# Counting the second edge lists of neighbouring node blocks into the stored count blocks of a graph-network kernel

## The chip, the cores and the metric

One core of one Trainium2 chip runs the whole program. The metric is the device time of one execution in microseconds (us), the median of several runs. Engines are named as in the profile: PE is the matrix engine (PEld its weight loads), DVE the vector engine, ACT the scalar engine, POOL the GpSimd engine, SP the sync engine, which here issues most DMAs.

## What is computed

Four graph layers run one after the other on 6250 nodes with 128 features and 106250 edges, each behind a layer norm and a ReLU and added to the residual. The change touches only the third:

```python
h = x @ W_pre + b_pre
src = edge_index[0]
dst = edge_index[1]
loop_mask = (src != dst).astype(h.dtype)[:, None]
for l in range(L):                      # L = 3
    msgs = h[src] * loop_mask
    agg = jax.ops.segment_sum(msgs, dst, num_segments=N)
    x_neigh = agg @ W_conv[l] + b_conv[l]
    h = jnp.concatenate([x_neigh, h], axis=-1) @ W_upd[l] + b_upd[l]
    h = jax.nn.relu(h)
```

The adjacency is the same in all three passes; only `h` changes.

## The kernel before, in words

The nodes are cut into 49 blocks of 128 (`BLKS`), and destination blocks are taken four at a time (`SPAN`), which gives 13 groups (`GRPS`): twelve wide ones of 512 columns, and a last narrow one with a single block, 128 columns. For a pair of a source block and a destination block the kernel makes a 128x128 matrix of edge counts. Two one-hot matrices, of the edges' source lanes and of their destination lanes, are built by DVE in one instruction for four destination blocks (L1849, output 128x1024 bf16), and PE multiplies them into `bs_c` (L1910, one 128-column matmul per destination block). ACT copies the counts as bf16 into the ring `kept`, which lies in `rings` (L1949). PE then adds state block times counts into `bs_a`. The state is held as three bf16 parts whose sum is the f32 value (`terms`: a slab in `slab_h` and two in `slab_ab`), so this takes three matmuls of 512 columns (L1894).

A list holds at most 128 edges. The pairs on the diagonal and beside it (`NEAR = (0, 1, -1)`) have a second list. Before the change these lists are **items of their own**: a group has `ITEMS` = 49 + 3 = 52 items, and item 49 + n holds, for each of the four destination blocks, the second list of its neighbour number n. In such an item the four destination blocks have different source blocks, so the sum can't be made 512 columns wide. It takes 4 x 3 matmuls of 128 columns (L1898).

`block_sums` is one unrolled loop over time steps `t` on each engine. In pass 1 (`t < once`, once = 13 x 52 = 676) each step builds one-hots, counts and sums. SP writes the counts to HBM in chunks of `KEEP` = 4 items (`adjacency`, L1988, 169 chunks of 512 KB). In passes 2 and 3 nothing is built: SP reads the chunks back (L1994, 338 loads), and PE only sums. The ring holds `AHEAD` = 6 chunks. Order and waits around the change:

- DVE builds the one-hots of step t into one of three buffers (`hot`, in `spare`) as soon as PE has counted step t - 3 (`built`).
- PE's order in a step of pass 1 is: count step t, then sum step t - 2 (`LAG`, `add_up`). It waits for `hot_ready` and, with two `bs_c` banks, for ACT's copy of step t - 2 (`counted`).
- SP loads a chunk into a ring slot once PE has summed the chunk that lay in it (`summed`, L1990). Before the very first load it waits until the last store has landed (L1993).
- Some steps after a group's last item (`ended(t, n)`) the group's update runs on the side: ACT takes the sum (L1957), PE multiplies it (L1922, L1923), ACT applies ReLU (L1962), PE turns it back (L1933), and ACT and DVE split it into the three parts (L1968, L1863, L1974, L1870). DVE's two pieces stand 16 and 20 steps after the group's last item.

## Time and profile before

| what | value |
|---|---|
| time, median of 3 runs | 6175.47 us (6167.67 to 6176.06) |
| the profiled execution's own time | 6182.98 us |
| its span in the trace | 6180.9 us |
| `block_sums`, first one-hots to last sum | 3309.7 to 4817.8 us |
| of it pass 1 (last count copied) | to 3918.2 us |
| of it passes 2 and 3 (first sum) | from 3924.9 us |
| granted clock of the core, mean | 0.942 of full |

A row of a timeline reads: start, duration, engine, line, operation, output and input, how many were merged (x4), and in brackets how long the engine sat idle before it and what it waited for. A matmul's own duration is longer than the distance to the next one, since matmuls are pipelined; the distance between starts is what a matmul costs in a stream.

### The profile page before, as it was taken

What the parts mean: (1) busy time and instruction counts of PE and PEld (TensorE: products, weight loads), DVE (VectorE), ACT (ScalarE), POOL (GpSimd) and SP (SyncE); (2) the same over time, 40 slices, a digit from 0 to 9 for tenths busy, and PEclk for the clock granted to TensorE, in tenths of its full rate; (3) what the DMA queues carried; (4) which work ended last, traced back from release to release, by engine and by line L of the source; (5) the groups of instructions that cost most, each with busy time, mean ns of one, the idle gap of its engine ahead of it and who ended that gap; (6) DMA issues with size and microseconds to landing.
All of it is one profiled execution on the core that took longest, in us unless ns stands there. A gap on an engine that the chain in (4) does not pass through costs nothing. (4 is left out here: it accounts for less than half of the span.)

```text
span 6180.9 us, 124456 instructions
## 1 busy us (share of the span) xinstructions
PE 4591.3 (74%) x31853; PEld 3611.3 (58%) x31854; DVE 3786.0 (61%) x12883; ACT 2797.8 (45%) x5826; POOL 2998.4 (49%) x3092
## 2 busy tenths in 40 slices
PE   0003677777773687777747999999999579999997
PEld 0002677777772677777744666444544467777776
DVE  8884666666666777767777777300000477777777
ACT  4001444444442344444436666200000278888887
POOL 3660777777773677777720000000000077777775
PEclk9999999999996899999978999999999899999998
DMA  1001222222242222222201333555655245555554
GB/s 36 1 2 45 50 54 54 54 54 54 54 49 45 44 53 53 54 53 53 54 18 79 144 144 142 198 192 191 218 188 191 89 129 148 146 148 147 147 148 129
DMA packets 347637, 594.95 MB, mean 96 GB/s; under 512 B 76767, under 2 KB 222128, under 8 KB 347216
## 3 DMA queue, kind: packets, MB, share of 16 engines
q1 hardware_dynamic: 237024, 348.44, 17.5%
q0 software_dynamic: 110192, 242.20, 16.7%
q14 instruction: 316, 2.59, 0.1%
q8 instruction: 105, 1.72, 0.1%
HBM read 483.72 MB, written 107.48 MB: 96 GB/s over the span
## 5 line engine op out<-in xcount | busy, mean ns | idle before, releaser
L1319 POOL DMA_INDIRECT rings<-tab,stage_idx x2720 | 2691.2, 989 | 849.1 <-issue 818.3
L1894 PE MATMUL bs_a<-rings,slab_ab 128*128 128x512 bf16 (+1 forms) x3822 | 1087.0, 369 | 0.0
L1304 POOL COPY stage_idx<-dst_idx 128x40 int32 (+1 forms) x44 | 17.6, 401 | 1811.7 <-POOLq L2006 1792.2
L1618 ACT ACTIVATE slab_ab<-a_x 128x512 f32<-128x512 f32 x460 | 274.7, 597 | 1356.4 <-PE a_x L1586 1321.5
L1584 PE MATMUL a_x<-quarter,rings 128*128 128x128 f32 x3680 | 859.6, 317 | 0.0
L1525 DVE SCALAR_TENSOR_TENSOR slab_acc<-slab_acc,slab_ab,a_o 128x129 f32 x1840 | 637.0, 346 | 348.1 <-PE a_o L1604 269.0
L1583 PE MATMUL a_x<-far_bf,slab_ab 128*128 128x128 bf16 x1840 | 417.7, 227 | 549.4 <-DVE slab_ab L1511 294.7
L1586 PE MATMUL a_x<-own,quarter 128*128 x3680 | 754.3, 289 | 0.0
L1894 PE MATMUL bs_a<-rings,slab_h 128*128 128x512 bf16 (+1 forms) x1911 | 699.8, 368 | 13.5 <-DMA rings<-adjacency 13.5
L1584 PEld LDWEIGHTS a_x<-quarter,rings 128*128 128x128 f32 x3680 | 596.0, 204 | 25.9
L1586 PEld LDWEIGHTS a_x<-own,quarter 128*128 128x128 f32 x3680 | 597.5, 204 | 0.1
L1627 ACT ACTIVATE slab_ab<-slab_ab 128x128 f32<-128x128 f32 x1840 | 582.9, 390 | 15.0 <-DVE slab_ab L1559 14.8
L1894 PEld LDWEIGHTS bs_a<-rings,slab_ab 128*128 128x128 bf16 x3822 | 369.4, 98 | 348.6 <-issue 10.6
L1583 PEld LDWEIGHTS a_x<-far_bf,slab_ab 128*128 128x128 bf16 x1840 | 189.5, 103 | 619.3 <-issue 490.6
L2200 PE MATMUL g_z<-w_edge,rings 128*128 128x256 f32 x1760 | 540.7, 389 | 0.3 <-ACT slab_h L2230 0.3
L1849 DVE TENSOR_TENSOR spare<-slab_ab,late 128x1024 bf16<-128x1024 bf16 x676 | 455.4, 690 | 120.0 <-PE bs_c L1910 117.8
L2202 PE MATMUL g_z<-slab_ab,slab_h 128*128 x1760 | 525.3, 380 | 0.0
L1604 PE MATMUL a_o<-rings,slab_ab 128*128 128x129 f32 x3680 | 494.7, 278 | 0.0
L1949 ACT ACTIVATE rings<-bs_c 128x512 bf16<-128x512 f32 (+1 forms) x676 | 387.0, 573 | 203.3 <-PE bs_c L1910 200.7
L1604 PEld LDWEIGHTS a_o<-rings,slab_ab 128*128 128x128 f32 x3680 | 458.4, 195 | 0.0
L1544 DVE CUSTOM_DVE_ANT_0 slab_ab<-a_x,slab_ab 128x128 f32<-128x128 f32 x1840 | 424.2, 285 | 20.3 <-ACT slab_ab L1618 16.0
L2173 DVE TENSOR_TENSOR slab_h<-g_z,rings 128x1024 f32<-128x1024 f32 x220 | 269.4, 1224 | 240.9 <-DMA rings<-tab,stage_idx 226.5
(415 smaller groups left out, 7916.1 us busy)
## 6 DMA issues: line engine op xcount, KB each, us to landing
rings<-adjacency SPq DMA_DIRECT2D x338, 512.0 KB
adjacency<-rings SPq DMA_DIRECT2D x169, 512.0 KB, 2.6
rings<-in_edge_t SPq DMA_DIRECT2D x880, 64.0 KB
rings<-tab,stage_idx POOLq DMA_INDIRECT x2720
tab<-rings SPq DMA_DIRECT2D x52, 131.0 KB, 2.3
tab<-rings SPq DMA_DIRECT2D x26, 256.0 KB, 2.1
grouped<-slab_acc POOLq DMA_INDIRECT x245, 2.1
out<-slab_x SPq DMA_DIRECT2D x1, 3072.0 KB
```

Source lines behind the costliest of these rows:

```text
L1319: pool.indirect_dma_start(out=place[:, slot, k, :], out_offset=None, in_=table, in_offset=bass.IndirectOffsetOnAxis(ap=stage_idx[:, half * ...
L1525: dve.scalar_tensor_tensor(acc, acc, decay[(rr - 4) % 5][:, k:k + 1], op[r][:, k, 0:D + 1], ALU.mult, ALU.add).then_inc(merged, 1)
L1544: last = dve.tensor_tensor_reduce(out=score[c][:, k, :], in0=xp[c][:, k, :], in1=score[c][:, k, :], scale=1.0, scalar=FLOOR, op0=ALU.add, ...
L1583: pe.matmul(xp[r][:, k, :], mask[r][:, k, :], far_bf[:], start=True, stop=False)
L1584: pe.matmul(xp[r][:, k, :], ring[:, rr, k, D + 1:D + 2].to_broadcast([P, P]), quarter[:], start=False, stop=False)
L1586: last = pe.matmul(xp[r][:, k, :], quarter[:], own[:, bass.ds(block_of[k], 1)].to_broadcast([P, P]), start=False, stop=True)
L1604: last = pe.matmul(op[c][:, k, 0:D + 1], prob_t[c][:, k, :], ring[:, (rr - 3) % ARING, k, 0:D + 1], start=True, stop=True)
L1627: act.activation(prob[c][:, k, :], score[c][:, k, :], ACT.Exp, bias=minus[c][:, k:k + 1], scale=1.0 - SLOPE)
L1849: dve.tensor_tensor(hot[t % 3], lanes, numbers.to_broadcast([P, 4, P, 2]), ALU.is_equal).then_inc(hot_ready, 1)
L1894: last = pe.matmul(ap[q % 2][:, 0:w], part[:, i * P:(i + 1) * P], counts[:, 0:w], start=(i == 0 and k == 0), stop=False)
L2200: pe.matmul(zp[c][:, k, :], ering[:, (r4 - 1) % RING, k, :], weights["edge"][:, :], start=True, stop=False)
L2202: last = pe.matmul(zp[c][:, k, :], hot_t[c][:, k, :], own_both[:, bass.ds(block_of[k], 1), :].rearrange("p b f -> p (b f)"), start=False, ...
```

## The change

The second lists are no longer items. The counts of both lists of a pair are added in PSUM, before ACT copies them, so that one count block holds all edges of the pair. `ITEMS` becomes 49, `once` 637. For the pairs on and beside the diagonal PE issues a second counting matmul onto the same 128 columns (L1924, `start=False`); the summing branch of L1898 is gone. The one-hots of a group's second lists are built by DVE in one go of three instructions (L1856), three items before the first near pair, into three new buffers at the ends of `slab_h`, `slab_b` and `slab_x`, and PE waits once per group for them (`near_ready`). The constant `lane2` moves from the end of `slab_b` into the weights of the first layer, which are no longer used then. As 637 is 91 x 7, a chunk becomes 7 items (`KEEP`, 896 KB) and the ring 3 chunks (`AHEAD`): 21 items in place of 24.

```diff
@@ -61,9 +61,9 @@
 SPAN = 4
 GRPS = -(-BLKS // SPAN)
 NEAR = (0, 1, -1)
-ITEMS = BLKS + len(NEAR)
-KEEP = 4
-AHEAD = 6
+ITEMS = BLKS
+KEEP = 7
+AHEAD = 3
 WINDOWS = 25 + len(NEAR)
 PASSES = 3
 NOBLOCK = 63 << 21
@@ -1707,7 +1707,7 @@
         narrow = lambda g: P if g == GRPS - 1 else SPAN * P
         state_t, agg_s = slab_acc[:, 0:BLKS * P], slab_acc[:, BLKS * P:BLKS * P + SPAN * P]
         remainder = slab_a[:, BLKS * P:BLKS * P + SPAN * P]
-        lane2 = slab_b[:, BLKS * P:BLKS * P + P].bitcast(BF16).rearrange("p (l e) -> p l e", e=2)
+        lane2 = weights["l0"][:, 0:P].bitcast(BF16).rearrange("p (l e) -> p l e", e=2)
 
         def terms(parity):
 
@@ -1814,7 +1814,8 @@
 
 
 
-            hot_ready, built, counted, summed = (sem(f"bs_{n}") for n in ("hot", "built", "counted", "summed"))
+            hot_ready, near_ready = sem("bs_hot"), sem("bs_near")
+            built, counted, summed = (sem(f"bs_{n}") for n in ("built", "counted", "summed"))
             taken, updated, relued, back = (sem(f"bs_{n}") for n in ("taken", "updated", "relued", "back"))
             high, left, middle, low = (sem(f"bs_{n}") for n in ("high", "left", "middle", "low"))
             stored, loaded = ([sem(f"bs_{n}{r}") for r in range(AHEAD)] for n in ("stored", "loaded"))
@@ -1822,7 +1823,11 @@
             chunks = once // KEEP
             LAG = 2
             span = lambda g: slice(g * SPAN * P, g * SPAN * P + narrow(g))
-            hot = [a[:, :].bitcast(BF16).rearrange("p (x l e) -> p x l e", x=4, e=2) for a in spare]
+            one_hots = lambda a: a.bitcast(BF16).rearrange("p (x l e) -> p x l e", x=4, e=2)
+            hot = [one_hots(a[:, :]) for a in spare]
+            hot_near = [one_hots(slab[:, BLKS * P:BLKS * P + SPAN * P]) for slab in (slab_h, slab_b, slab_x)]
+            first_near = lambda g: max(0, g * SPAN - 1)
+            last_near = lambda g: min(BLKS - 1, g * SPAN + SPAN)
             lanes = lane2.unsqueeze(1).to_broadcast([P, 4, P, 2])
             kept = rings[:, 0:AHEAD * KEEP * SPAN * P // 2].bitcast(BF16).rearrange("p (r f) -> p r f", f=SPAN * P)
 
@@ -1842,11 +1847,17 @@
                         for t in range(PASSES * once + 30):
                             if t < once:
                                 g, i = divmod(t, ITEMS)
+                                in_pairs = lambda a: a.rearrange("p (x e) -> p x e", e=2).unsqueeze(2).to_broadcast(
+                                    [P, 4, P, 2])
+                                if i == max(0, first_near(g) - 3):
+                                    if g:
+                                        dve.wait_ge(built, (g - 1) * ITEMS + last_near(g - 1) + 1)
+                                    for n in range(len(NEAR)):
+                                        dve.tensor_tensor(hot_near[n], lanes, in_pairs(near_numbers(g)[:, n, :]),
+                                                          ALU.is_equal).then_inc(near_ready, 1)
                                 if t >= 3:
                                     dve.wait_ge(built, t - 2)
-                                numbers = pair_numbers(g)[:, i, :] if i < BLKS else near_numbers(g)[:, i - BLKS, :]
-                                numbers = numbers.rearrange("p (x e) -> p x e", e=2).unsqueeze(2)
-                                dve.tensor_tensor(hot[t % 3], lanes, numbers.to_broadcast([P, 4, P, 2]),
+                                dve.tensor_tensor(hot[t % 3], lanes, in_pairs(pair_numbers(g)[:, i, :]),
                                                   ALU.is_equal).then_inc(hot_ready, 1)
                             q = ended(t, 16)
                             if q is not None:
@@ -1884,20 +1895,14 @@
                             else:
                                 chunk = t // KEEP - chunks
                                 pe.wait_ge(loaded[chunk % AHEAD], 16 * (chunk // AHEAD + 1))
-                                if g == 0 and i < BLKS and i % SPAN == 0:
+                                if g == 0 and i % SPAN == 0:
                                     pe.wait_ge(low, (n - 1) * GRPS + i // SPAN + 1)
                             if i == 0 and q >= 2:
                                 pe.wait_ge(taken, q - 1)
                             counts = kept[:, t % (AHEAD * KEEP), :]
                             for k, part in enumerate(terms(n % 2)):
-                                if i < BLKS:
-                                    last = pe.matmul(ap[q % 2][:, 0:w], part[:, i * P:(i + 1) * P], counts[:, 0:w],
-                                                     start=(i == 0 and k == 0), stop=False)
-                                for u in range(w // P if i >= BLKS else 0):
-                                    b = min(max(0, g * SPAN + u + NEAR[i - BLKS]), BLKS - 1)
-                                    last = pe.matmul(ap[q % 2][:, u * P:(u + 1) * P], part[:, b * P:(b + 1) * P],
-                                                     counts[:, u * P:(u + 1) * P], start=False,
-                                                     stop=(i == ITEMS - 1 and k == 2 and u == w // P - 1))
+                                last = pe.matmul(ap[q % 2][:, 0:w], part[:, i * P:(i + 1) * P], counts[:, 0:w],
+                                                 start=(i == 0 and k == 0), stop=(i == BLKS - 1 and k == 2))
                             last.then_inc(summed, 1)
 
                         for t in range(PASSES * once + 30):
@@ -1906,9 +1911,18 @@
                                 pe.wait_ge(hot_ready, t + 1)
                                 if t >= 2:
                                     pe.wait_ge(counted, t - 1)
+                                i = t % ITEMS
+                                if i == first_near(g):
+                                    pe.wait_ge(near_ready, (g + 1) * len(NEAR))
                                 for u in range(narrow(g) // P):
-                                    last = pe.matmul(cp[t % 2][:, u * P:(u + 1) * P], hot[t % 3][:, u // 2, :, u % 2],
-                                                     hot[t % 3][:, 2 + u // 2, :, u % 2], start=True, stop=True)
+                                    twice = i - (g * SPAN + u) in NEAR
+                                    to = cp[t % 2][:, u * P:(u + 1) * P]
+                                    last = pe.matmul(to, hot[t % 3][:, u // 2, :, u % 2],
+                                                     hot[t % 3][:, 2 + u // 2, :, u % 2], start=True, stop=not twice)
+                                    if twice:
+                                        second = hot_near[NEAR.index(i - (g * SPAN + u))]
+                                        last = pe.matmul(to, second[:, u // 2, :, u % 2],
+                                                         second[:, 2 + u // 2, :, u % 2], start=False, stop=True)
                                 last.then_inc(built, 1)
                             if LAG <= t < PASSES * once + LAG:
                                 add_up(t - LAG)
```

How this moves the instructions shows at three places. **PE, pass 1, the end of group 0.** Before, the three items of second lists follow the last source block (`bs_c` are counts, `bs_a` sums, `spare` the one-hots; each row with x8 is two parts of the state):

```order
L1910 MATMUL bs_c<-spare 128x128 x4
L1898 MATMUL bs_a<-rings,slab_h 128x128 x4
L1898 MATMUL bs_a<-rings,slab_ab 128x128 x8
L1910 MATMUL bs_c<-spare 128x128 x4
L1898 MATMUL bs_a<-rings,slab_h 128x128 x4
L1898 MATMUL bs_a<-rings,slab_ab 128x128 x8
L1910 MATMUL bs_c<-spare 128x128 x4
```

With the change there is no L1898, in any pass. What takes its place stands between the counts of the near source blocks, here the first two of group 1 (`slab_h`, `slab_ab` and `slab_x` are the new one-hot buffers):

```order
L1920 MATMUL bs_c<-spare 128x128
L1924 MATMUL bs_c<-slab_x 128x128
L1920 MATMUL bs_c<-spare 128x128 x3
L1904 MATMUL bs_a<-rings,slab_h 128x512
L1904 MATMUL bs_a<-rings,slab_ab 128x512 x2
L1920 MATMUL bs_c<-spare 128x128
L1924 MATMUL bs_c<-slab_h 128x128
L1920 MATMUL bs_c<-spare 128x128
L1924 MATMUL bs_c<-slab_x 128x128
L1920 MATMUL bs_c<-spare 128x128 x2
```

The 36 small sums of a group are gone from each pass, and 12 counts stay, in pass 1 alone, each behind the count that it is added to.

**DVE, pass 1, groups 0 to 2.** Before, one-hots came one per item, and only the update's two pieces stood between them:

```order
L1849 TENSOR_TENSOR spare<-slab_ab,late 128x1024 x69
L1863 TENSOR_TENSOR slab_ab<-bs_t,slab_h 128x512
L1849 TENSOR_TENSOR spare<-slab_ab,late 128x1024 x4
L1870 TENSOR_TENSOR slab_ab<-slab_ab 128x512
L1849 TENSOR_TENSOR spare<-slab_ab,late 128x1024 x48
```

Now:

```order
L1856 TENSOR_TENSOR slab_h<-w_l,late 128x1024
L1856 TENSOR_TENSOR slab_ab<-w_l,late 128x1024
L1856 TENSOR_TENSOR slab_x<-w_l,late 128x1024
L1860 TENSOR_TENSOR spare<-w_l,late 128x1024 x49
L1856 TENSOR_TENSOR slab_h<-w_l,late 128x1024
L1856 TENSOR_TENSOR slab_ab<-w_l,late 128x1024
L1856 TENSOR_TENSOR slab_x<-w_l,late 128x1024
L1860 TENSOR_TENSOR spare<-w_l,late 128x1024 x17
L1874 TENSOR_TENSOR slab_ab<-bs_t,slab_h 128x512
L1860 TENSOR_TENSOR spare<-w_l,late 128x1024 x4
L1881 TENSOR_TENSOR slab_ab<-slab_ab 128x512
```

The count stays 52 per group, but three of them now stand in a row ahead of the one-hots of an item, at the start of the stage and once in each group.

**SP, the stage's DMAs**, as a piece of the difference:

```order
-L1979 UNCONDITIONAL_BRANCH
+L1993 UNCONDITIONAL_BRANCH
 L935 TENSOR_LOAD in_order
 L1718 COMPARE_AND_BRANCH
-L1988 DMA adjacency<-rings 128x2048 x169
-L1994 DMA rings<-adjacency 128x2048 x338
+L2002 DMA adjacency<-rings 128x3584 x91
+L2008 DMA rings<-adjacency 128x3584 x182
 L1718 UNCONDITIONAL_BRANCH
```

There are fewer and larger transfers: 91 x 7 = 637 items in place of 676 per pass.

## Rows read from the trace of the kernel before

**Rows 1.** The page: span, busy time of engines, DMA issues (KB each, us to landing).
```profile
span 6180.9 us, 124456 instructions
PE 4591.3 (74%) x31853; PEld 3611.3 (58%) x31854; DVE 3786.0 (61%) x12883; ACT 2797.8 (45%) x5826; POOL 2998.4 (49%) x3092
...
adjacency<-rings SPq DMA_DIRECT2D x169, 512.0 KB, 2.6
```

**Rows 2.** Busy time by stretch: pass 1 wide, pass 1 narrow, pass 2 wide.
```profile
core 0: us, PE busy (x) PEld busy (x) DVE busy (x) ACT busy (x) POOL busy (x), PEclk, DMA share, GB/s
3404.00:3451.00 47.00, 46.86 (x394) 28.63 (x392) 35.68 (x54) 32.00 (x56) 0.00 (x0) 1.00 0.35 139
3874.00:3918.00 44.00, 40.61 (x336) 24.72 (x334) 40.78 (x65) 23.94 (x69) 0.00 (x0) 0.79 0.48 192
4100.00:4200.00 100.00, 100.00 (x539) 49.39 (x538) 4.15 (x6) 7.54 (x12) 0.00 (x0) 1.00 0.59 190
```

**Rows 3.** The sums' instructions (tile bs_a): min/median/max ns, first and last start us.
```profile
L1898 PE MATMUL bs_a<-rings,slab_h x441: 217/219/314, 3356.9 to 4817.7; 128*128 128x128 bf16 x147
```

**Rows 4.** Timeline of pass 1, group 0: start, us, engine, operation, [idle before].
```profile
3354.03 0.40 PE L1910 MATMUL bs_c<-spare 128*128 128x128 bf16 x4
...
3354.46 0.69 DVE L1849 TENSOR_TENSOR spare<-slab_ab,late 128x1024 bf16<-128x1024 bf16 x1 [0.19 <-PE bs_c L1910]
...
3354.91 0.40 PE L1910 MATMUL bs_c<-spare 128*128 128x128 bf16 x4
...
3355.57 0.43 PEld L1910 LDWEIGHTS bs_c<-spare 128*128 128x128 bf16 x4
...
3356.90 0.38 PE L1898 MATMUL bs_a<-rings,slab_h 128*128 128x128 bf16 x4
...
3359.59 0.38 PE L1894 MATMUL bs_a<-rings,slab_h 128*128 128x512 bf16 x1
```

**Rows 5.** Timeline of pass 2: a wide item, and the second lists of group 11.
```profile
4290.26 0.38 PE L1894 MATMUL bs_a<-rings,slab_h 128*128 128x512 bf16 x1
...
4290.91 0.38 PE L1894 MATMUL bs_a<-rings,slab_h 128*128 128x512 bf16 x1
...
4354.43 0.39 PE L1898 MATMUL bs_a<-rings,slab_h 128*128 128x128 bf16 x4
...
4356.44 0.22 PE L1894 MATMUL bs_a<-rings,slab_h 128*128 128x128 bf16 x1
...
4356.61 0.22 PE L1894 MATMUL bs_a<-rings,slab_h 128*128 128x128 bf16 x1
```

**Rows 6.** Timeline of pass 1's first one-hots, and of its narrow group.
```profile
3309.69 3.70 DVE L1849 TENSOR_TENSOR spare<-slab_ab,late 128x1024 bf16<-128x1024 bf16 x6 [0.75 <-PEq L1729]
...
3914.29 0.29 PE L1910 MATMUL bs_c<-spare 128*128 128x128 bf16 x1
...
3914.89 0.29 PE L1910 MATMUL bs_c<-spare 128*128 128x128 bf16 x1
```

**Rows 7.** Timeline of the step from pass 1 to pass 2.
```profile
3918.22 0.28 ACT L1949 ACTIVATE rings<-bs_c 128x128 bf16<-128x128 f32 x1 [0.32 <-PE bs_c L1910]
...
3921.19 12.30 SPq L1994 DMA_DIRECT2D rings<-adjacency  x8
...
3924.93 0.61 PE L1894 MATMUL bs_a<-rings,slab_h 128*128 128x512 bf16 x1 [5.79 <-DMA rings<-adjacency]
```

**Rows 8.** Timeline of pass 2's narrow group: chunks arriving at PE.
```profile
4370.94 0.23 PE L1894 MATMUL bs_a<-rings,slab_h 128*128 128x128 bf16 x1 [0.45 <-DMA rings<-adjacency]
...
4372.22 0.39 PE L1894 MATMUL bs_a<-rings,slab_h 128*128 128x512 bf16 x1 [0.44 <-DMA rings<-adjacency]
```

**Rows 9.** Clock and busy time by microsecond in and after the narrow groups.
```profile
3899.00:3900.00 1.00, 0.16 (x2) 0.16 (x3) 1.00 (x3) 0.14 (x1) 0.00 (x0) 0.56 0.55 225
3929.00:3930.00 1.00, 1.00 (x4) 0.36 (x3) 0.00 (x0) 0.00 (x0) 0.00 (x0) 0.58 1.02 414
...
4366.00:4367.00 1.00, 0.69 (x12) 0.51 (x10) 0.00 (x0) 0.00 (x0) 0.00 (x0) 1.00 1.05 430
```

## The prediction

> **What bounds the kernel now.** I began with the page. Its busy line gives PE 74% of a 6180.9 us span and no engine near 100% [rows 1]; that is a mean over stages, so it decides nothing. The change lies in `block_sums`, 3309.7 to 4817.8 us, so the next view is busy time by stretch inside it. In a wide stretch of pass 1 PE is busy 46.86 of 47.00 us, DVE 35.68 and ACT less; in pass 2 PE is busy 100.00 of 100.00 us and the other engines nearly idle; the clock is 1.00, PE's upper level of 2.4 GHz, in both. In the narrow group at the end of pass 1 it is DVE that is full (40.78 of 44.00 us) and the clock has partly fallen to 0.50, the level of 1.2 GHz [rows 2, 9]. So in the twelve wide groups of each pass **PE's stream of matmuls sets the time**, and a matmul that leaves it is a gain. In the narrow group of pass 1 the one-hots set it: counts start 0.60 us apart [rows 6], which is DVE's pace. In the narrow group of passes 2 and 3 the loads set it: a chunk of 4 items reaches PE every 1.28 us [rows 8], while PE needs 4 x 0.17 = 0.67 us for it [rows 5]. There a matmul less is worth nothing.
>
> **Pass sums that go.** The second lists of a wide group cost 36 matmuls of 128 columns in each pass. In pass 2 three such items last from 4354.43 to 4356.44, 2.01 us or 56 ns each [rows 5]. In pass 1 they last from 3356.90 to 3359.59 [rows 4], 2.69 us, for 48 matmuls of this size, again 56 ns each: 12 of these are their counts, which stay but move to the near pairs, so 2.0 us are saved here too. 12 groups x 3 passes x 2.01 us = **-72.4 us**. The narrow groups' share (9 matmuls per pass out of the 441 + 882 [rows 3]) is hidden and taken as 0; its cover is DVE's pace or the loads.
>
> The row gives 56 ns. A rule speaks for another figure: the Trainium skill, TensorE: Matmul & The Clock Gate, section Back-to-back issue gap, puts a stream of weight load and matmul pairs of 128 columns at about 81 ns each. By it the 36 x 36 matmuls would be worth 105 us and not 72; the trace does not agree with it here.
>
> **Counts that are added to.** A second count goes onto the same 128 PSUM columns as the one just before it. If PE had to let the first finish (0.22 us from start to end [rows 5] in place of 0.056), each of some 145 pairs would cost 0.16 us, 23 us in all. But in the narrow group three sums in a row go to the same 128 columns, and an item takes 0.17 us, 0.056 each [rows 5]. So I take 0, and keep 23 as the far end.
>
> **One-hots in a burst.** DVE still builds 52 per group, but three of them now come in a row. Back to back it starts one every (3.70 - 0.69) / 5 = 0.60 us [rows 6]. At the start of the stage PE waits for the first one-hot anyway, and now three stand ahead of it: **+1.8 us**. In group 1 and after, DVE begins the burst one pace after the last one-hot and not when a buffer comes free, so the next one-hot is late by 3 x 0.60 - (0.88 - 0.60) = 1.53 us; 0.88 is the distance of two counts [rows 4]. Its slack: DVE starts at 3354.46, right after the count that started at 3354.03, and is done at 3355.15. The count that needs it comes three steps of 0.88 after 3354.03, at 3356.67, and the weights must start 0.21 before (3355.57 against a count at 3355.79), at 3356.46 [rows 4]. The slack is 1.31 us, so PE stalls some 0.22 us, 0.25 with a semaphore's way. 11 groups (1 to 11): **+2.8 us**. DVE then gains back 0.28 us per item. In groups 5 and 6 the burst stands at items 16 and 20, where also a piece of the update comes, about as long as a one-hot; I add 0.3 each, **+0.6 us**. Behind the late one-hot on PE is the sum of two items earlier, and behind that ACT's copy; both have slack and nobody else waits. In the narrow group DVE has 52 one-hots before and after: 0. The far ends are 0 and the whole 1.8 us x 11 = 20 us, if PE drew the one-hots just in time.
>
> **Larger chunks, fewer of them.** A chunk grows from 512 to 896 KB. At 1.28 us per 512 KB [rows 8] that is 0.96 us more per transfer. Between pass 1 and 2 nothing covers them: the last count is copied at 3918.22, its chunk is stored (2.6 us to landing [rows 1]), the first load is issued at 3921.19 and PE starts at 3924.93 [rows 7]. Both transfers grow: 2 x 0.96 = **+2.0 us**. In wide groups a slot is refilled while PE works on the other two: 14 items of 0.65 us [rows 5] = 9.1 us, where it was 20 items. A load took 3.74 us as the first of a burst [rows 7], so 4.7 us now: hidden, and 4 us to spare. In pass 1 a store has 14 x 0.88 = 12 us and needs 3.6: hidden. In the narrow group of passes 2 and 3, 28 items have to be fetched beyond what the ring holds, before (52 - 24) and after (49 - 21) alike; but PE waits for a whole chunk of 7, so the last arrival is later by about one grain's difference, 0.96 us, twice: **+2.0 us**, with 0 and 6 as ends. The three waits of SP on stores in place of six cost nothing.
>
> **Sum.** -72.4 + 1.8 + 2.8 + 0.6 + 2.0 + 2.0 = **-63.2 us**. The profiled execution took 6182.98 us, its span is 6180.9; it would come to 6119.8. It lies 7.5 us above the median of the runs shown, 6175.47. Taken from the median, the forecast is **6112 us**, a gain of 1.0%. Other stages are not touched.
>
> **The rivals.**
> 1. **The bursts are bare.** DVE's lead doesn't carry over, and every burst stalls PE for 1.8 us: +20 in place of +3.4, 6129 us. For it: only three buffers. Against: the 1.31 us of slack in the rows. Chance 0.12.
> 2. **The clock falls in the narrow groups.** In pass 1's narrow group it fell at 3899 (0.56 in that microsecond), with PE's items 0.60 us apart [rows 6, 9], and when PE starts again at 3924.93 it works until 3929 at the lower level [rows 7, 9]: a stretch of 5 us that does the work of 2.5. In pass 2's narrow group PE's waits between chunks kept the clock at 1.00 (microsecond 4366 [rows 9]). With 7-item chunks both bursts and waits are 1.75 times as long, and the stretch lasts some 10 us. If it falls there, pass 3 starts slow: +2.5 us, 6115 us. The Trainium skill, TensorE: Matmul & The Clock Gate, section HAM oscillation, describes just this, short bursts of matmuls with waits for DMA between them that bring the clock down each time, and so speaks against the larger chunk. By that rule it would be 6115 us. Chance 0.14.
> 3. **Added counts wait for each other**: +23 us, 6135 us. Chance 0.03, for the narrow group's rows speak against it.
> 4. **The ring of three runs dry, and the kernel is slower.** The place is the wait on `loaded` at each chunk of passes 2 and 3. It decides from a load time of 9.1 us: beyond that each of 2 x 12 x 7 = 168 chunks waits for the difference. The gain of 63 us is eaten at 63.2 / 168 = 0.38 us, a load of 9.5 us. With loads of 10 us: 0.93 x 168 = 156 us, 6268 us. Against: 4.7 us by the rows, and DMAs that are 0.59 busy at 190 GB/s in pass 2 [rows 2], which doesn't rise with the chunk. Chance 0.03.
> 5. **81 ns**, the page's figure, from the part above: 105 us in place of 72, 6080 us. The rows speak plainly against it: 0.01.
> 6. **The change doesn't do what it says**: sums of second lists still issued somewhere. The order of instructions has none left, so I give it nothing.
>
> **How the numbers follow.** The forecast has 0.67. Its own ends: no stall and no coarser grain, 6112 - 8 = 6104; and the runs of the kernel before spread by 8 us downward, hence 6097. Upward, bare bursts and the fallen clock, +16 and +2.5, give 6131, with 2 for the grain 6133. The range 6097 to 6133 leaves out rivals 3 to 5 and some of the noise. A measurement of this kernel can tell about 0.2%, 12 us, from no change. All cases but the fourth gain over 37 us: faster 0.96, same 0.01, slower 0.03.
>
> **What the profile after would show.** No rows of small sums; PE full in wide stretches, a wide group shorter by about 2 us in passes 2 and 3 and by 1.7 in pass 1; `block_sums` shorter by 63 us. Waits of PE for one-hots of about 0.25 us once a group: over 1 us would be rival 1. PE's wait between pass 1 and 2 near 8 us. Loads from issue to landing under 5 us, and no wait of PE for them in wide groups: any there would be rival 4. A granted clock of 1.00 at the start of pass 3: 0.5 would be rival 2. Another stage's change by over 8 us would make the sum wrong for a reason that I don't see.

## The result, and the profile after

The changed kernel takes 6114.94 us, the median of 4 runs (6110.64 to 6125.92). The kernel before takes 6174.49 us (4 runs, 6167.67 to 6176.06). The ratio is 0.9908, with a 95% interval of 0.9891 to 0.9926: **faster by 59.5 us**, where 63.2 us were forecast. The profiled execution took 6110.64 us, its span is 6108.7.

The page of the kernel after (span; busy us, share and instructions of each engine; DMA issues), beside [rows 1]:

```profile
span 6108.7 us, 121447 instructions
PE 4535.7 (74%) x30528; PEld 3552.1 (58%) x30529; DVE 3779.6 (62%) x12883; ACT 2777.7 (45%) x5787; POOL 2999.2 (49%) x3092
...
adjacency<-rings SPq DMA_DIRECT2D x91, 896.0 KB, 3.5
```

PE is busy 55.6 us less, 4591.3 to 4535.7, with 1325 matmul records less. A store takes 3.5 us where it took 2.6, so 384 KB more cost 0.9 us, as the 0.96 that was read from [rows 8]. The same three stretches as in [rows 2], the narrow group of pass 1 by itself, and three single microseconds, to be read beside those of [rows 9]:

```profile
core 0: us, PE busy (x) PEld busy (x) DVE busy (x) ACT busy (x) POOL busy (x), PEclk, DMA share, GB/s
3404.00:3451.00 47.00, 46.86 (x367) 27.66 (x364) 36.89 (x56) 31.88 (x56) 0.00 (x0) 1.00 0.34 138
3845.00:3888.00 43.00, 37.67 (x298) 22.42 (x296) 40.09 (x66) 21.65 (x65) 0.00 (x0) 0.79 0.44 177
3859.00:3888.00 29.00, 24.02 (x179) 14.24 (x180) 27.88 (x47) 12.66 (x46) 0.00 (x0) 0.68 0.47 191
4100.00:4200.00 100.00, 100.00 (x459) 46.05 (x457) 4.15 (x6) 7.54 (x12) 0.00 (x0) 1.00 0.55 189
4316.00:4317.00 1.00, 0.04 (x1) 0.04 (x2) 0.00 (x0) 0.00 (x0) 0.00 (x0) 0.87 1.03 430
4317.00:4318.00 1.00, 1.00 (x10) 1.00 (x11) 0.00 (x0) 0.00 (x0) 0.00 (x0) 0.50 0.97 401
4321.00:4322.00 1.00, 0.72 (x4) 0.37 (x5) 0.00 (x0) 0.28 (x1) 0.00 (x0) 1.00 0.69 217
```

The bounds are where they were: PE full in the wide stretches, with fewer instructions in them; DVE full in the narrow group of pass 1; DMA full in the narrow group of pass 2. (The stretches of 43 and 44 us that are named pass 1's narrow group begin some 14 us before it. In the group itself DVE is busy 27.88 of 29.00 us, so the reading holds there too.) The last three rows show something new. In the narrow group of pass 2 the granted clock falls to 0.50, PE's level of 1.2 GHz, and it is back at 1.00 in microsecond 4321, as pass 3's first wide item starts.

The clearest ruler lies in ACT's take of a finished sum. ACT waits for each group's last matmul, and the distance of two takes is the time of a group. Two of pass 2, in the timeline of ACT, before and then after:

```profile
4284.86 0.60 ACT L1957 ACTIVATE slab_acc<-bs_a 128x512 f32<-128x512 f32 x1 [25.28 <-PE bs_a L1898]
4320.75 0.60 ACT L1957 ACTIVATE slab_acc<-bs_a 128x512 f32<-128x512 f32 x1 [25.28 <-PE bs_a L1898]
```

```profile
4235.81 0.60 ACT L1971 ACTIVATE slab_acc<-bs_a 128x512 f32<-128x512 f32 x1 [23.27 <-PE bs_a L1904]
4269.69 0.60 ACT L1971 ACTIVATE slab_acc<-bs_a 128x512 f32<-128x512 f32 x1 [23.27 <-PE bs_a L1904]
```

A wide group went from 35.89 to 33.88 us, 2.01 us less. Put together over the stage, from the first one-hot to the last take (a group lasts from the take before to its own; the forecast is split by the prediction's terms):

| part of the stage | before | after | measured | forecast |
|---|---|---|---|---|
| pass 1, group 0 | 52.36 | 51.48 | -0.9 | -0.2 |
| pass 1, groups 1 to 11 | 526.41 | 506.87 | -19.5 | -18.7 |
| pass 1, narrow | 30.72 | 30.82 | +0.1 | 0 |
| pass 2, group 0 with the step to it | 42.66 | 42.05 | -0.6 | 0.0 |
| passes 2 and 3, 22 wide groups | 789.6 | 745.4 | -44.2 | -44.2 |
| pass 2 narrow and pass 3's group 0 | 50.30 | 50.19 | -0.1 | -1.0 |
| pass 3, narrow | 16.30 | 18.67 | +2.4 | +1.0 |
| the stage | 1508.4 | 1445.5 | **-62.9** | **-63.2** |

The two profiled executions differ by 72.4 us, which by chance is also the prediction's term for the sums, and more than the stage gives. The other 10 us lie before the stage, in code that is the same: it starts at 3309.7 us in the one and at 3299.7 in the other. What follows it takes 1362.9 and 1363.5 us. In the eleven kernels below, whose code ahead of the stage is the same too, it starts between 3293.8 and 3306.5, and what follows it takes 1363.9 to 1369.6 us. So single executions differ by up to 16 us from work that nobody touched. The prediction had named a change of over 8 us in another stage as a sign that its sum was wrong; that sign came, and the spread of these starts explains it. For the same reason **the experiments are read by the time of the stage**, not by their total.

### The profile page after: what moved, and what is told of

Read it like the earlier page. It is cut to its first block and busy times, and to the rows that moved or that the text cites. A ratio compares the mean times of both kernels' runs of the same rounds, so it can differ in the third digit from the quotient of the medians.

```text
span 6108.7 us, 121447 instructions
## 1 busy us (share of the span) xinstructions
PE 4535.7 (74%) x30528; PEld 3552.1 (58%) x30529; DVE 3779.6 (62%) x12883; ACT 2777.7 (45%) x5787; POOL 2999.2 (49%) x3092
## 5 line engine op out<-in xcount | busy, mean ns | idle before, releaser
L1860 DVE TENSOR_TENSOR spare<-w_l,late 128x1024 bf16<-128x1024 bf16 x637 | 425.7, 689 | 108.2 <-PE bs_c L1920 95.6
L1963 ACT ACTIVATE rings<-bs_c 128x512 bf16<-128x512 f32 (+1 forms) x637 | 364.7, 573 | 205.1 <-PE bs_c L1920 186.1
```

What stands on the lines that cost most here:

```text
L1860: dve.tensor_tensor(hot[t % 3], lanes, in_pairs(pair_numbers(g)[:, i, :]), ALU.is_equal).then_inc(hot_ready, 1)
```

## The experiments

Edits of e1 are made to the kernel before, all others to the kernel after. "Stage" is the time from the first one-hot to the last take: 1508.4 us before, 1445.5 after. e1 to e8 are one execution each; that is enough for a wide group of passes 2 and 3, which took the same time to 0.01 us in every execution with the same code, but not for the step between passes and the narrow groups of passes 2 and 3, which vary by 1 to 4 us (see e9).

### e1: the small sums out, nothing else

```diff
-                                for u in range(w // P if i >= BLKS else 0):
+                                for u in range(w // P - 1 if i >= BLKS and k == 2 else 4, w // P):
```

> The kernel before, with 11 of the 12 small sums of each second-list item left out (one is kept to close the group), so the second lists are counted, stored and loaded but mostly not added. Nothing else moves. Measured by the time from one group's sum taken by ACT to the next. If 56 ns per small matmul is right: a wide group of passes 2 and 3 falls from 35.89 to 34.05 us (33 x 0.056), 24 of them give 44 us. In pass 1 the three items become bound by ACT's copies or the one-hots at 0.60 us each, so only 1.0 to 1.8 us of 48.03 go, some 17 us over 12 groups. Narrow groups unchanged (15.2 and 16.3 us). The stage, 1508.4 us, comes to about 1447. Rival, 81 ns per small matmul: a wide group of 33.2 us.

Measured: 6121.19 us (the kernel before, run beside it: 6175.61), stage 1450.9. Wide groups of passes 2 and 3 take 34.05 us, so 33 small matmuls are worth 35.89 - 34.05 = 1.84 us, 56 ns each; at 81 ns they would be worth 2.67. In pass 1 a group takes 46.97 in place of some 48.03, only 1.06 less: three items in a row now hold little but their four counts, and their one-hots still have to be built (from 3320 to 3840 us PE's weight loads wait for a one-hot 22 times, 10 times in the kernel before). **The sums are the gain**: taking them out and leaving everything else gives 57.4 of the 62.9 us.

### e2: the three one-hots spread, three items apart

```diff
-                                if i == max(0, first_near(g) - 3):
-                                    if g:
-                                        dve.wait_ge(built, (g - 1) * ITEMS + last_near(g - 1) + 1)
-                                    for n in range(len(NEAR)):
+                                for ng, n in near_at.get(t, ()):
+                                    if ng:
+                                        dve.wait_ge(built, (ng - 1) * ITEMS + last_near(ng - 1) + 1)
...
```

`near_at` puts them 9, 6 and 3 items ahead of the group's first near pair.

> The changed kernel with the three one-hots of the second lists at three different items (9, 6 and 3 items ahead of the first near pair) and not in a row, except in group 0. If the burst is what makes PE wait: groups 1 to 11 of pass 1 fall from a mean of 46.2 to 45.9 us, group 7 from 47.1 to 45.9, the stage by 3 to 4 us from 1445.5. If DVE has no lead to give and each extra one-hot costs its 0.3 us anyway: no gain, or up to 0.5 us more per group. Passes 2 and 3 unchanged at 33.88 us per wide group.

### e3: a fourth one-hot buffer

```diff
-            hot = [one_hots(a[:, :]) for a in spare]
+            hot = [one_hots(a[:, :]) for a in spare] + [one_hots(rings[:, 5376:5888])]
...
-                                if t >= 3:
-                                    dve.wait_ge(built, t - 2)
+                                if t >= 4:
+                                    dve.wait_ge(built, t - 3)
...
```

> The changed kernel with a fourth buffer for one-hots (in the free end of the rings), the bursts left as they are. DVE's lead grows by one item, 0.88 us. If both waits of PE for one-hots, at the burst (about 0.2 us) and at the update's piece at item 16 (about 0.4 us), come from the lead of three buffers: both go, a pass 1 wide group falls from 46.2 to about 45.5 us, the stage by 7 to 8 us to 1438. If they come from something else, nothing changes.

Measured, both: stages 1446.6 (e2) and 1445.0 (e3). Groups 1 to 10 of pass 1 are 462.6 us after, 461.2 with e2 and 461.6 with e3; before less 2.01 per group they would be 460.2. Spreading takes away 1.5 of these 2.4 us, the fourth buffer 1.0. Both are less than was expected: the stages are 1.2 us longer and 0.5 shorter than after, where 3 to 4 and 7 to 8 less were forecast. (In e2 the narrow group of pass 2 and group 0 of pass 3, which the edit does not touch, took 3.7 us more.) The reason is in the waits of pass 1's wide groups (3320 to 3840 us; engine, line, waited for, us in total, times, longest). Before:

```profile
PEld bs_c L1910 <- DVE spare L1849: 6.3, 10, 0.6
```

After:

```profile
PEld bs_c L1920 <- DVE spare L1860: 11.9, 21, 1.3
```

And e3:

```profile
PEld bs_c L1920 <- DVE spare L1860: 5.6, 10, 0.7
PEld bs_c L1920 <- DVE rings L1860: 3.2, 4, 1.3
```

PE waited for a one-hot **once per group already before the change**, ten times 0.6 us of the weight loads. One by one in the timeline, the 21 waits after are of two kinds. Eleven, 0.44 to 0.64 us each, stand behind the update's second piece (L1881): they are the old ones, with one group more in the window. The other ten are the change's own and stand behind a burst: 0.24 to 0.70 us, and one of 1.30 us in group 7, which the timeline of the kernel after shows:

```profile
3646.83 0.69 DVE L1856 TENSOR_TENSOR slab_x<-w_l,late 128x1024 bf16<-128x1024 bf16 x1
3647.43 1.89 DVE L1860 TENSOR_TENSOR spare<-w_l,late 128x1024 bf16<-128x1024 bf16 x3
3648.17 0.23 PEld L1920 LDWEIGHTS bs_c<-spare 128*128 128x128 bf16 x4 [1.30 <-DVE spare L1860]
```

The fourth buffer takes away seven of the ten waits at bursts. It leaves those of groups 6, 7 and 8, and all eleven of the other kind. So **a deeper lead does remove the stall of a burst that stands alone; it does not remove the one at the update's piece**, which is older than the change. The timeline of e3 shows what stays:

```profile
3413.98 0.62 ACT L1988 ACTIVATE slab_ab<-slab_ab 128x512 bf16<-128x512 f32 x1
...
3414.63 0.69 DVE L1881 TENSOR_TENSOR slab_ab<-slab_ab 128x512 bf16<-128x512 f32 x1 [1.31 <-ACT slab_ab L1988]
...
3415.24 0.68 DVE L1860 TENSOR_TENSOR rings<-w_l,late 128x1024 bf16<-128x1024 bf16 x1
...
3415.98 0.23 PEld L1920 LDWEIGHTS bs_c<-rings 128*128 128x128 bf16 x4 [0.63 <-DVE rings L1860]
```

DVE stands idle for 1.31 us at L1881, the second piece of the update, because ACT has not finished its part of it. The one-hot at L1860 is queued behind that piece, and PE waits for it. With four buffers its own was free by then: the count of four items earlier had long run.

### e6: the update's pieces later

```diff
-                            q = ended(t, 16)
+                            q = ended(t, 18)
...
-                            q = ended(t, 20)
+                            q = ended(t, 24)
```

> The changed kernel with DVE's two pieces of the update moved from 16 and 20 steps after a group's last item to 18 and 24. The trace of the fourth buffer shows DVE waiting 1.3 us for ACT in front of each piece, in its own order, with one-hots queued behind. If that is the wait that is left: 0.3 us less in each pass 1 group from the second on, 46.2 to about 45.9 us, the stage by 3 us. If the burst alone makes PE wait: no change.

Measured: 6107.56 us (before: 6176.19), stage 1443.4. Groups 1 to 10 are 459.1 us, 3.6 less than after (0.3 a group were forecast) and 1.1 less than the 460.2 that the kernel before would give. The waits on ACT's part of L1881, 12.8 us in ten waits after, are gone from the list, and 21 waits for one-hots became ten:

```profile
PEld bs_c L1920 <- DVE spare L1860: 4.5, 10, 0.7
```

This settles the cause of the older stall: **it is the place of the pieces in DVE's order, not the depth of the one-hots' ring**. It does not do away with the bursts' own waits: of the ten that are left nine stand behind a burst (0.24 to 0.73 us) and one, in group 7, behind the moved piece. 1.6 of the 3.6 us come from groups 5 to 7, where bursts and pieces had stood close together; the other 2.0 are 0.1 to 0.5 us in each of the other seven, and as the ten groups end 1.1 us below the kernel before less its sums, at least that much is a stall that it had as well.

### e4: a ring of two chunks

```diff
-AHEAD = 3
+AHEAD = 2
```

> The changed kernel with a ring of 2 chunks of 7 items in place of 3. A load now has 7 items, 4.53 us, to arrive in a wide group of passes 2 and 3, and not 9.1. By my sum a load takes at most 4.7 us: a wide group stays between 33.9 and 35.1 us (7 waits of at most 0.2 us), narrow groups grow by some 5 us each. By the rival that the ring of three is near running dry (a load of about 9 us) each chunk waits 4.5 us and a wide group takes 65 us. Pass 1 unchanged, as a store needs 3.5 us and has 6.2.

Measured: 6165.47 us, stage 1489.4, 44 us longer. Wide groups of passes 2 and 3 take 34.2 to 36.2 us (33.9 to 35.1 were forecast), the narrow ones 23.9 and 23.4. PE waits 41 times for loads, 43.2 us in all. One of them, in the timeline of e4:

```profile
4105.44 4.85 SPq L2008 DMA_DIRECT2D rings<-adjacency  x2
...
4110.05 0.10 PEld L1904 LDWEIGHTS bs_a<-rings,slab_h 128*128 128x128 bf16 x1 [0.60 <-DMA rings<-adjacency]
```

A load is issued at 4105.44 and its data are used at 4110.05: 4.6 us, where 4.7 were forecast. Seven items last 7 x 0.65 = 4.5 us, so a ring of two runs dry by 0.1 us and a semaphore's way, and a ring of three has 4.5 us to spare. That is one load; others took longer, such as the one issued at 4094.84 and used at 4100.70, 5.9 us. Rival 4 had the right place and the wrong load time.

### e5: chunks of one item, a ring of 21

```diff
-KEEP = 7
-AHEAD = 3
+KEEP = 1
+AHEAD = 21
```

> The changed kernel with chunks of 1 item (128 KB) and a ring of 21 chunks, so the same 21 items in the ring, only the grain is changed. If the grain is what the larger chunk costs: the gap from the last copied count of pass 1 to the first sum of pass 2, 8.4 us with 896 KB and 6.4 us with 512 KB, comes to about 4.5 us; pass 2's narrow group and the group after it, 50.2 us together (48.3 is what the 4-item grain would give: 50.3 less 2.0), come to 47 to 48 us; the clock stays at 1.00 there, since PE's bursts and waits are short. Wide groups stay at 33.88 us. Rival: transfers with 1 KB per partition are slower than the 200 GB/s that PE's sums need, and wide groups of passes 2 and 3 grow beyond 34 us.

Measured: 6113.72 us (before: 6176.19), stage 1449.8, 4.4 us longer than after. For the step between passes the direction of the forecast holds, and three quarters of its size. The timeline of the kernel after, to be read against [rows 7]:

```profile
3887.88 0.28 ACT L1963 ACTIVATE rings<-bs_c 128x128 bf16<-128x128 f32 x1 [0.32 <-PE bs_c L1924]
...
3892.05 11.85 SPq L2008 DMA_DIRECT2D rings<-adjacency  x4
...
3896.55 0.61 PE L1904 MATMUL bs_a<-rings,slab_h 128*128 128x512 bf16 x1 [7.75 <-DMA rings<-adjacency]
```

The step is 3896.55 - 3887.88 = 8.67 us with chunks of 7 items, 6.71 with 4 [rows 7] and, in e5, 3889.58 - 3883.93 = 5.65 with 1: 3.0 us less than with 7, where 3.9 were forecast. Group 0 of pass 2 is nevertheless 3.0 us longer than after (45.06 and 42.05). For the narrow groups the grain fell: they do not become shorter (17.55 and 17.43 us against 17.44 and 18.67), the narrow group of pass 2 with the group after it takes 53.6 us where 47 to 48 were forecast, and the clock falls there, where it was to stay at 1.00. The busy time of the same twelve microseconds at the end of pass 2, in e5 and then in the kernel after:

```profile
4310.00:4322.00 12.00, 7.72 (x62) 4.11 (x60) 0.00 (x0) 0.28 (x1) 0.00 (x0) 0.74 0.84 250
```

```profile
4310.00:4322.00 12.00, 7.72 (x94) 6.68 (x91) 0.50 (x1) 0.28 (x1) 0.00 (x0) 0.86 0.94 341
```

Small chunks arrive sooner one by one, but fewer bytes arrive in all: 250 GB/s against 341. The edit changes more than the grain, though. It also gives SP seven times as many loads to issue, in the timeline of SP's queue in e5 around pass 2's narrow group:

```profile
4307.61 10.40 SPq L2008 DMA_DIRECT2D rings<-adjacency  x22
```

That is one load every 0.475 us, with no pause for PE's uneven pace, and 128 KB per 0.475 us can't be more than some 276 GB/s (an estimate from this row). At the start of pass 2, where each of the first 21 loads also waits for 21 semaphores, they are issued 1.02 us apart, and PE's items follow at that pace; this is why group 0 grew. How much of the 250 GB/s is SP's pace and how much the size of the transfers, e5 does not tell. The Trainium skill, DMA: Bandwidth & Descriptors, section Measured (HBM→SBUF, 128 partitions, SWDGE, issued from GpSimd), asks for transfers of 1 MiB and more for the better part of the bandwidth; these rows agree in direction for 128 KB against 896, with SP's pace mixed in. They do not rank 512 KB below 896: the kernel before moved 375 GB/s in the twelve microseconds from 4361, inside its narrow group of pass 2.

### e7: one-hots of the used half in the narrow group

```diff
+            used = lambda g, a: a[:, 0:4:2] if g == GRPS - 1 else a
...
-                                dve.tensor_tensor(hot[t % 3], lanes, in_pairs(pair_numbers(g)[:, i, :]),
+                                dve.tensor_tensor(used(g, hot[t % 3]), used(g, lanes), used(g, in_pairs(pair_numbers(g)[:, i, :])),
```

The same is done to `hot_near`.

> The changed kernel with the narrow group's one-hots cut to the half that is used (128x512 in place of 128x1024). If DVE's pace of 0.60 us sets pass 1's narrow group: with some 0.35 us per one-hot the group falls from 30.8 us to 18 to 22 us, below which PE at its lower clock level (4 matmuls of 0.11 us per item) and ACT's copy of 0.28 us hold it. Everything else as in the changed kernel. If something else sets it: still about 30 us.

Measured: 6102.80 us, stage 1437.7. The narrow group of pass 1 went from 30.8 to 20.8 us. DVE's timeline in e7:

```profile
3860.67 7.46 DVE L1862 TENSOR_TENSOR spare<-w_l,late 128x512 bf16<-128x512 bf16 x22
```

A one-hot comes every 7.46 / 22 = 0.34 us in place of 0.60 [rows 6]. That is the test of the statement that DVE is the cover of the narrow group: make DVE faster, and the group is shorter by 10 us. The stage gains only 7.7, since group 0 of pass 2 is 2.8 us longer. The last stores now come closer together, 2.4 and 3.35 us apart where one takes 3.5 to land, and the first load is issued 6.1 us after the last store, where it was 3.9 in the kernel after. PE's wait at the step is 10.4 us in place of 7.75.

### e8: the narrow group's counts packed four to a slot

```diff
-                            counts = kept[:, t % (AHEAD * KEEP), :]
+                            counts = kept_at(t)
...
+            def kept_at(t):
+                g, i = divmod(t % once, ITEMS)
+                first = (i % SPAN) * P if g == GRPS - 1 else 0
+                return kept[:, slot(t) % (AHEAD * KEEP), first:first + narrow(g)]
```

`slot` counts four items of the narrow group as one, and the waits and transfers go by it: 602 slots in place of 637 per pass.

> The changed kernel with the narrow group's 49 count blocks packed four to a slot of 512 columns, so that a pass has 86 chunks of 7 slots in place of 91, and the narrow group 2 chunks in place of 7. If loads set the narrow group of passes 2 and 3: pass 2's falls from 17.4 us to about 10.6 (49 x 0.167 us and 2.4 for the update), with the group after it from 50.2 to 44 to 45 us, pass 3's from 18.7 to about 11 us, and the clock stays at 1.00 there: the stage by 13 to 14 us. If the wait there is for something else: no change.

Measured: 6096.89 us, stage 1429.7, 15.7 less than after. ACT's takes around the narrow group of pass 2 in e8:

```profile
4300.72 0.60 ACT L1987 ACTIVATE slab_acc<-bs_a 128x512 f32<-128x512 f32 x1 [23.27 <-PE bs_a L1920]
...
4311.47 0.28 ACT L1987 ACTIVATE slab_acc<-bs_a 128x128 f32<-128x128 f32 x1 [4.55 <-PE bs_a L1920]
```

The group takes 10.75 us, in both passes, where it took 17.4 and 18.7. The clock stays at 1.00 in both, and group 0 of pass 3 takes 32.3 us. So the loads did set these groups: three of four bytes in them were never used. (The edit takes away both bytes and transfers, two chunks in place of seven, and does not tell one from the other.)

### e9: the changed kernel again, and e10: e6, e7 and e8 together

> The changed kernel once more, beside the two below on one chip. The stage was 1445.4 us; the kernels that differ from it only in pass 1 gave 17.3 to 18.9 us for pass 2's narrow group and 32.7 to 36.6 for the group after it, with the clock down to 0.50 for a while. I expect the stage again within 1443 to 1449 us, the time before the stage anywhere from 3293 to 3310 us, since that was the spread of nine executions with identical code there, and a median 58 to 66 us under the kernel before.

> Narrow one-hots halved, narrow counts packed and the update's pieces later, all three on the changed kernel. They touch different places, so the gains of the stage should add: 10.0 + 15.8 + 3.6 us less than 1445.4, about 1416 us, and a median of 6085 us. If they hide one another: more than 1420 us.

Measured, e9: 6121.57 us (5 runs, 6114.73 to 6124.98) against 6172.77 before (9 runs), ratio 0.9916 (0.9903 to 0.9930), stage 1448.8. The gain of the median is 51.2 us, outside the 58 to 66 that were expected; by its interval it is 43 to 60 us, which overlaps the 46 to 67 of the first comparison. It is the same kernel as after, and the 3.4 us more of the stage lie mostly at one place. Pass 2's narrow group with pass 3's group 0 takes 54.04 us (50.30 before, of which 2.01 should have gone), and pass 3's narrow group 19.01 (16.30 before). So the narrow groups cost 5.8 + 2.7 us more than before there. The timeline and a microsecond of busy time at the start of pass 3 in e9:

```profile
4323.84 1.06 PE L1904 MATMUL bs_a<-rings,slab_ab 128*128 128x512 bf16 x2 [3.22 <-DMA rings<-adjacency]
```

```profile
4324.00:4325.00 1.00, 1.00 (x3) 0.30 (x2) 0.00 (x0) 0.00 (x0) 0.00 (x0) 0.50 0.99 401
```

PE waits 3.22 us for the chunk and then runs pass 3's first wide items at half the clock, until the granted clock is back at 1.00 at 4326.7: rival 2, in the very kernel that was changed. The 2.9 us at half clock cost 1.4; most of the rest of the 4.1 us by which this group 0 is longer than in the first profile is the wait.

e10: 6088.3 us (4 runs, 6084.28 to 6101.01), ratio 0.987 (0.9855 to 0.9885), stage 1418.3. The three edits' separate gains of 2.0, 7.7 and 15.7 us would give 1420.0, so they add up. It lies between the 1416 that was forecast and the 1420 beyond which they would hide one another.

### e11: e10, and the first loads ahead of the last stores

```diff
...
                         for c in range(chunks):
+                            if c >= chunks - 2:
+                                load(c - chunks + 2)
                             sp.wait_ge(counted, items_to((c + 1) * KEEP - 1))
                             sp.dma_start(adjacency[c], place(c)).then_inc(stored[c % AHEAD], 16)
...
```

Here `load(c)` issues load c of pass 2. A load waits for the stores of its own slot and of its own chunk, not for all stores.

> As the run before, and the first two loads of pass 2 are issued before pass 1's last two stores, as soon as their slot is free, in place of after the last store has landed. If the gap between passes 1 and 2 (7.8 to 9 us of PE waiting for a load) is only SP's order: it falls below 1 us and the stage to about 1408 us, the median to 6077 us. If PE then waits for the third chunk instead: some 3 us of it come back.

Measured: 6078.44 us (5 runs, 6072.62 to 6083.1), ratio 0.9848 (0.9834 to 0.9861), stage 1405.5: **94 us less than the kernel before**, the fastest of all. In e10, PE's wait at the step (the waits from 3840 to 3950 us) is

```profile
PE bs_a L1922 <- DMA rings<-adjacency: 10.4, 1, 10.4
```

and in e11 no such wait of a matmul is listed, only one of 0.5 us of a weight load. Its timeline of SP's queue shows loads (L2024) between stores (L2030):

```profile
3865.62 0.32 SPq L2024 DMA_DIRECT2D rings<-adjacency  x1
3870.09 0.32 SPq L2030 DMA_DIRECT2D adjacency<-rings  x1
3875.69 9.47 SPq L2024 DMA_DIRECT2D rings<-adjacency  x4
```

Group 0 of pass 2 goes from 45.1 to 32.5 us. Of these 12.6 us, 10.4 are the wait; the rest goes with the clock, whose mean from 3840 to 3885 us is 1.00 in e11 and 0.89 in e10.

## Why the prediction was right, step by step

**What bounds the kernel.** Right at all three places, and each was moved by its own edit: PE's stream in wide groups (e1), DVE in the narrow group of pass 1 (e7), the loads in the narrow groups of passes 2 and 3 (e8).

**Pass sums that go, -72.4 us.** Right: 2.01 us per wide group, to the hundredth, in the 22 groups that nothing else touches. Rival 5's 81 ns is refuted by e1. That the narrow groups' small sums are worth nothing is borne out in pass 1 (+0.1 us) and by e1, whose narrow group of pass 2 takes 15.13 us for 15.18 before.

**Counts that are added to, 0.** Right. A timeline of the kernel after, an item with one added count:

```profile
3307.08 0.39 PE L1920 MATMUL bs_c<-spare 128*128 128x128 bf16 x4
...
3307.31 0.22 PE L1924 MATMUL bs_c<-slab_ab 128*128 128x128 bf16 x1
...
3307.37 0.38 PE L1904 MATMUL bs_a<-rings,slab_h 128*128 128x512 bf16 x1
```

Five counts take 3307.37 - 3307.08 = 0.29 us, 0.058 each. Rival 3 would have shown 0.16 more.

**One-hots in a burst, +1.8, +2.8 and +0.6.** At the start the first count comes 3302.22 - 3299.67 = 2.55 us after the first one-hot, 0.74 before the change (3310.44 against the first of [rows 6]): +1.8, as said. But group 0 got 0.7 us of it back, about 0.4 of it because PE then ran at the lower level for 4.2 us (to 3306.4) and not for 5.0 (to 3315.4). In groups 1 to 11, +2.6 us where +3.4 were forecast. The sum is near and its parts are not. I had 0.25 us for every burst and 0.3 more in groups 5 and 6. Measured against the kernel before less 2.01 us a group, groups 5 to 7 cost 1.9 us together, 1.1 of them in group 7 alone, and the other eight 0.6, under 0.1 each (groups 5 to 7 take 46.37, 46.50 and 47.10 us against 45.9 to 46.2 in the rest of groups 1 to 10). The step that was incomplete is "DVE then gains back 0.28 us per item": it left out that DVE also stands still at the update's second piece, in every group and before the change too, 1.3 us of waiting for ACT in most of them. I had put the pieces down as busy time of 0.3 us in two groups. In group 7 the burst comes four items behind that piece, too few to win the lead back (4 x 0.28 = 1.1 us), and this group was not on my list at all. I had looked only at what DVE does there, not at what it waits for. That two such misses nearly cancel is luck.

**Larger chunks at the step, +2.0.** Measured 8.67 - 6.71 = +1.96. That it fits to 0.04 us is luck: the other four kernels with the same chunks and an untouched narrow group of pass 1 (e2, e3, e6, e9) have steps of 10.05, 9.89, 9.39 and 8.92 us, and e1, with the old chunks, 7.13. Group 0 of pass 2 is still 0.6 us below the forecast, again since PE is at the lower level for less long: it runs full from 3900.3, 3.8 us after its start, where it was 4.9 [rows 7, 9].

**Larger chunks in narrow groups, +2.0.** This is the term that was mis-sized. After: 50.19 - 48.29 = +1.9 in pass 2 (48.29 is 50.30 less the 2.01 of group 0 of pass 3) and +2.4 in pass 3, **+4.3 us**. Over the six kernels that have 7-item chunks and nothing changed in these groups (after, e2, e3, e6, e7, e9) the means are +3.7 and +2.1, 5.8 us, at the upper of the ends that I gave. The fallen clock has a share in it, see rival 2. The arrivals of chunks are not even. PE's timeline in the kernel after, the first item of each chunk:

```profile
4311.13 0.23 PE L1904 MATMUL bs_a<-rings,slab_h 128*128 128x128 bf16 x1 [0.85 <-DMA rings<-adjacency]
...
4313.79 0.23 PE L1904 MATMUL bs_a<-rings,slab_h 128*128 128x128 bf16 x1 [1.31 <-DMA rings<-adjacency]
...
4316.97 0.29 PE L1904 MATMUL bs_a<-rings,slab_h 128*128 128x128 bf16 x1 [1.83 <-DMA rings<-adjacency]
...
4321.28 0.39 PE L1904 MATMUL bs_a<-rings,slab_h 128*128 128x512 bf16 x1 [0.29 <-DMA rings<-adjacency]
```

They come 2.66 and 3.18 us apart, where 1.28 x 7 / 4 = 2.24 would be even. I had counted one grain per group. Why the later chunks come more slowly was not tried alone and stays open; that loads are what the groups wait for is shown by e8. The rate of the DMA engines is not all of it. At the end of pass 3, where no load follows, PE waits 1.92 us (to 4743.00) for the last chunk, and in the two microseconds before it comes the DMA engines do little:

```profile
4741.00:4742.00 1.00, 0.08 (x2) 0.00 (x0) 0.00 (x0) 0.00 (x0) 0.00 (x0) 1.00 0.24 100
4742.00:4743.00 1.00, 0.00 (x0) 0.00 (x1) 0.00 (x0) 0.00 (x0) 0.00 (x0) 1.00 0.05 22
4743.00:4744.00 1.00, 1.00 (x13) 1.00 (x14) 0.00 (x0) 0.00 (x0) 0.00 (x0) 0.71 0.00 0
```

That load was issued at 4735.97, so a single load took 7.0 us to its use. The prediction's sign, loads under 5 us, is met by the 4.6 us of e4, and missed by its 5.9 and here.

**Rival 2, the fallen clock**, had 0.14, and **its mechanism came**: the clock fell to 0.50 in the narrow groups of passes 2 and 3 in all eight kernels whose chunks there hold seven items or one (after, e2 to e7, e9), and not in the kernel before and e1 (4 items), nor in e8, e10 and e11 (packed). The price that I gave it, that pass 3 starts slow, came in some of them. In the kernel after the clock is back at 1.00 for the first wide item at 4321.28; in e2 and e9 PE starts pass 3 at 4321.07 and 4323.84 and the clock is back at 4324.7 and 4326.7, which costs 1.8 and 1.4 us, for the 2.5 that I gave it. (Their group 0 of pass 3 takes 36.6 and 36.9 us in place of 32.8; the rest of that is the wait in front of it, 2.67 and 3.22 us.) A second price I had not seen: in pass 3's narrow group the clock is at 0.50 from 4743.4 (the last of the rows above), and the last seven items take 2.13 us to ACT's take, where at full clock they would take some 1.4 (an estimate: 7 x 0.17, and 0.2 for the rest as in the kernel before, whose last four take 0.88). That is some 0.7 of the 2.4 us of that group. I judged the rival by the kernel before, whose waits in pass 2's narrow group are mostly 0.42 to 0.45 us; here they grow to 0.85 and 1.31, and the clock falls during a third, of 1.83. One long wait alone did not do it: the kernel before has one of 1.34 us in that group and one of 1.97 in pass 3's, and stays at 1.00. The Trainium skill, TensorE: Matmul & The Clock Gate, section HAM oscillation, was the better guide than my chance: short bursts with waits for DMA did bring the clock down, and did so with shorter waits than the page's example has.

**Rival 1, bare bursts** (+20): refuted, the bursts cost 2.6 us in groups 1 to 11. Its sign, a wait of over 1 us for a one-hot, came once, in group 7. **Rival 4, the ring runs dry**: refuted by e4, for a ring of three. **Rival 6**: no small sum is left.

**The sum.** The stage gives -62.9 for -63.2. That its errors cancelled makes it closer than it deserved: 2.1 us too much in group 0 of pass 1, groups 1 to 11 and group 0 of pass 2, and 2.3 too little in the narrow groups. The median's gain of 59.5 lies 3.4 us from the stage's, as the spread of the other stages lets one expect. In e9 the same kernel gained 51.2 us over the one before, and 63.2 lies just outside that interval. So the total is known to some 10 us only, and it is the stage, not the median, that bears the forecast out.

## What to carry to other kernels

Where one engine is full, read the price of an instruction as the distance of two starts in its own stream and multiply; that gave the gain of the wide groups to the hundredth of a microsecond. Where a stream stalls, ask what the late producer was waiting for in its own order, before giving it more buffers, and tell the stalls apart one by one: a fourth buffer took away most of the bursts' waits and gave 1.0 us; moving two pieces of an update by 2 and 4 items took away the others and gave 3.6. And look at the narrow rest of a tiled loop as a stage of its own: here it had other bounds than the loop, and cutting its unused columns (e7, e8) and changing the queue's order at its end (e11) gave most of another 43 us (e9 to e11), after a change of 60.

## What the runs showed of the hardware that I had not expected

- In the narrow groups of passes 2 and 3 the clock fell in seven kernels of seven with chunks of seven items, which PE works off in 1.2 us (7 x 0.17) and then waits for the next; in the kernel after the waits before and at the fall are 0.85, 1.31 and 1.83 us. It fell with chunks of one item too (e5). With waits of mostly 0.4 to 0.5 us between chunks of four items, and single ones of up to 1.97, it stayed at 1.00 in the same places, in two of two.
- Loads of 128 KB, many of them queued and issued 0.475 us apart, moved 250 GB/s over twelve microseconds; loads of 896 KB moved 341 over the same stretch and up to 430 in single microseconds, and loads of 512 KB 375 over twelve.
- A load of 896 KB took 4.6 and 5.9 us from issue to use in wide groups of e4 and 7.0 at the end of pass 3, the last two of them with the DMA engines at shares of 0.24 and 0.05.
- The same code ahead of the stage took 3293.8 to 3309.7 us in thirteen executions. That is a quarter of this change's gain, and the median over several runs, or the time of the stage alone, is needed to see it.
